# A normalised state kept in DRAM instead of recomputed in the GRU, and a shorter unrolled head of the sums

## What was changed

The normalised tile `hn` is stored to a new DRAM tensor (`dr.hn`) in `relate`, one tile behind x2, and the GRU loads it as its state; GpSimd's two operations a tile are gone, and so are the kept mean and inverse with ScalarE's copy of the mean. VectorE writes `hn` again only once its store two tiles before is done. The loads of the GRU's weight rows come behind the store of the last `hn`. In the sums, the unrolled part of the loop ends at tile 8 (HEAD) instead of 10, and TensorE waits for `red_ready >= t - 1` from tile 8 on, where tiles 8 and 9 waited for `t - HEAD + 1` (1 and 2). The tensor operations of the GRU read the loaded tile behind one semaphore (48) for its three loads.

```diff
-def relate(nc, ins, cst, dr, plan, parts, w_rows, mean, inv):
+def relate(nc, ins, cst, dr, plan, parts, w_rows):
...
         got = [sem(f"got{b}") for b in range(B)]
-        stored, red_stored = ([sem(f"{n}{b}") for b in range(2)] for n in ("stored", "red_stored"))
+        stored, hn_stored, red_stored = ([sem(f"{n}{b}") for b in range(2)] for n in ("stored", "hn_stored", "red_stored"))
         var_ready, std_ready, begun, taken, inverted = (sem("var_ready"), sem("std_ready"), sem("begun"), sem("taken"),
                                                         sem("inverted"))
-        mean_kept = sem("mean_kept")
         normed, hi_ready, rest_ready, lo_ready = sem("normed"), sem("hi_ready"), sem("rest_ready"), sem("lo_ready")
...
-            for t in range(HEAD + 2):
-                step(t, t // 2, t % 2, t if t < HEAD else t % 2)
-            with engine.Fori(HEAD // 2 + 1, NT // 2) as k:
+            for t in range(HEAD):
+                step(t, t // 2, t % 2, t)
+            with engine.Fori(HEAD // 2, NT // 2) as k:
                 for b in range(2):
...
+                def store_normed(u, b):
+                    sp.wait_ge(normed, u + 1)
+                    sp.dma_start(dr.hn[rows(u), :], hn[b % 2][:]).then_inc(hn_stored[b % 2], 16)
+
                 def step(k, b):
...
                     sp.dma_start(dr.x2[rows(t), :], out[b % 2][:]).then_inc(stored[b % 2], 16)
+                    if not early(t - 1):
+                        store_normed(t - 1, b + 1)
...
                 tile_loop(sp, step, n=B, ahead=B, behind=2)
+                store_normed(NT - 1, NT - 1)
                 load_gru_rows(sp, ins, cst, w_rows)
...
                     sp.wait_ge(stored[b], 16 * uses(b))
+                    sp.wait_ge(hn_stored[b], 16 * uses(b))
                     sp.wait_ge(red_stored[b], 16 * uses(b))
...
                         return
-                    pe.wait_ge(red_ready, t - HEAD + 1 if isinstance(t, int) and t < HEAD + 2 else t - 1)
+                    pe.wait_ge(red_ready, t - 1)
                     for s in range(NT):
...
                     norm_root(nc, cst, small[b % 2]).then_inc(std_ready, 1)
-                    nc.scalar.copy(mean[:, bass.ds(t, 1)], small[b % 2][:, 6:7]).then_inc(mean_kept, 1)
...
             def _(dve):
-                def norm_of(u, b):
+                def norm_of(u, use, b):
                     if not early(u - 2):
-                        dve.wait_ge(rest_ready, u - 1)
-                    nc.vector.tensor_scalar(hn[b][:], out[b][:], small[b][:, 6:7], inv[:, bass.ds(u, 1)],
-                                            ALU.subtract, ALU.mult).then_inc(normed, 1)
+                        dve.wait_ge(hn_stored[b], use * 16)
+                    nc.vector.tensor_scalar(hn[b][:], out[b][:], small[b][:, 6:7], small[b][:, 9:10], ALU.subtract,
+                                            ALU.mult).then_inc(normed, 1)
...
                     dve.wait_ge(std_ready, u + 1)
-                    nc.vector.reciprocal(inv[:, bass.ds(u, 1)], small[b][:, 8:9]).then_inc(inverted, 1)
+                    nc.vector.reciprocal(small[b][:, 9:10], small[b][:, 8:9]).then_inc(inverted, 1)
...
                         dve.wait_ge(inverted, t)
-                        norm_of(t - 1, before_d)
-                    if not early(t - 2):
-                        dve.wait_ge(mean_kept, t - 1)
+                        norm_of(t - 1, before_use, before_d)
                     dve.wait_ge(taken, t + 1)
...
                 dve.drain()
-                norm_of(u, d)
+                norm_of(u, use, d)
                 remain(NT - 2, 1 - d)
...
-def gru(nc, ins, cst, dr, w_rows, sums, source, state_mean, state_inv, result, stats):
+def gru(nc, ins, cst, dr, w_rows, sums, states, source, result, stats):
...
-        loaded, before_loaded = ([sem(f"{n}{b}") for b in range(B)] for n in ("loaded", "before_loaded"))
-        state_centred, state_ready = sem("state_centred"), sem("state_ready")
+        loaded = [sem(f"loaded{b}") for b in range(B)]
         turned, xT_ready, product = sem("turned"), sem("xT_ready"), sem("product")
...
                     sp.dma_start(x[b][0][:], sums[rows(t), :]).then_inc(loaded[b], 16)
-                    sp.dma_start(before[b][:], source[rows(t), :]).then_inc(before_loaded[b], 16)
+                    sp.dma_start(x[b][1][:], states[rows(t), :]).then_inc(loaded[b], 16)
+                    sp.dma_start(before[b][:], source[rows(t), :]).then_inc(loaded[b], 16)
...
-                def turn(t, b, loads):
-                    pe.wait_ge(loaded[b], loads * 16)
-                    pe.wait_ge(state_ready, t + 1)
+                def turn(b, loads):
+                    pe.wait_ge(loaded[b], loads * 48)
                     for i in range(2):
...
                     if not past(t + 1):
-                        turn(t + 1, (b + 1) % B, k + 1 + (b + 1) // B)
+                        turn((b + 1) % B, k + 1 + (b + 1) // B)
                     pe.wait_ge(xT_ready, t + 1)
...
-                turn(0, 0, 1)
+                turn(0, 1)
                 loop(pe, step)
...
                     nc.vector.tensor_tensor(hidden[d][:], hidden[d][:], gate[d][:, 0:D], ALU.mult)
-                    dve.wait_ge(state_ready, t + 1)
+                    dve.wait_ge(loaded[b], (k + 1) * 48)
                     nc.vector.tensor_tensor(kept[d][:], gate[d][:, D:2 * D], x[b][1][:], ALU.mult)
...
                 finish(NT - 1, (NT - 1) % 2)
-
-            @block.gpsimd
-            def _(pool):
-                def step(k, b):
-                    t = k * B + b
-                    pool.wait_ge(before_loaded[b], k * 16 + 16)
-                    if not at_start(k):
-                        pool.wait_ge(used, t - (B - 1))
-                    spread = lambda a: a[:, bass.ds(t, 1)].to_broadcast([P, D])
-                    nc.gpsimd.tensor_tensor(x[b][1][:], before[b][:], spread(state_mean), ALU.subtract).then_inc(state_centred, 1)
-                    pool.wait_ge(state_centred, t + 1)
-                    nc.gpsimd.tensor_tensor(x[b][1][:], x[b][1][:], spread(state_inv), ALU.mult).then_inc(state_ready, 1)
-
-                loop(pool, step)
...
     dr.h1, dr.h2 = scratch("h1", NP), scratch("h2", NP)
-    dr.own, dr.red = scratch("own", NP), scratch("red", NP)
+    dr.own, dr.hn, dr.red = scratch("own", NP), scratch("hn", NP), scratch("red", NP)
     dr.packed = nc.dram_tensor("packed", [N_EDGES + 2 * P, 1], I32, kind="Internal").ap()
...
         w_rows = sb("gru_rows", [P, 2, 3 * KD, D])
-        mean2, inv2 = sb("x2_mean", [P, NT]), sb("x2_inv", [P, NT])
         with ExitStack() as graph:
...
                 with nc.sbuf_tensor("parts_rel", [P, NT, 2 * D], F16) as parts:
-                    relate(nc, ins, cst, dr, plan, parts, w_rows, mean2, inv2)
+                    relate(nc, ins, cst, dr, plan, parts, w_rows)
         E1 = ins["L1_ffn_gate_w"].shape[1]
         x3, stats3 = sb("x3", [P, NT, D]), sb("x3_stats", [P, NT, 2])
-        gru(nc, ins, cst, dr, w_rows, dr.red, dr.x2, mean2, inv2, x3, stats3)
+        gru(nc, ins, cst, dr, w_rows, dr.red, dr.hn, dr.x2, x3, stats3)
         with ExitStack() as mix:
```

## What the kernel has to compute

```python
def _layernorm(x, axis=-1, eps=1e-05):
    m = jnp.mean(x, axis=axis, keepdims=True)
    v = jnp.var(x, axis=axis, keepdims=True)
    return (x - m) / jnp.sqrt(v + eps)

def _L1_gnn_ref(h, relvectors, w_ih, w_hh, b_ih, b_hh, edge_src, edge_dst, edge_rel):
    def _gru_cell(x, h, w_ih, w_hh, b_ih, b_hh):
        gi = x @ w_ih.T + b_ih
        gh = h @ w_hh.T + b_hh
        i_r, i_z, i_n = jnp.split(gi, 3, axis=-1)
        h_r, h_z, h_n = jnp.split(gh, 3, axis=-1)
        r = jax.nn.sigmoid(i_r + h_r)
        z = jax.nn.sigmoid(i_z + h_z)
        n = jnp.tanh(i_n + r * h_n)
        return (1.0 - z) * n + z * h
    msg = h[edge_src] + relvectors[edge_rel]
    red = jax.ops.segment_sum(msg, edge_dst, num_segments=h.shape[0])
    return _gru_cell(red, h, w_ih, w_hh, b_ih, b_hh)

x = x + _L0_gnn_ref(_layernorm(x), ...)      # three graph layers
x = x + _L0_ffn_ref(_layernorm(x)[None], ...)[0]   # mixture of 8 experts
x = x + _L1_gnn_ref(_layernorm(x), L1_gnn_relvectors, ..., src, dst, edge_type_16)
x = x + _L1_ffn_ref(_layernorm(x)[None], ...)[0]   # mixture of 16 experts
```

## Baseline

| what | value |
| --- | --- |
| time, median of 3 runs | 1791.57 us (1790.29 to 1794.89) |
| profiled execution, its own time | 1790.29 us |
| its span | 1788.5 us |
| mean granted TensorE clock | 0.887 of full speed |
| PE busy | 1487.1 us (83%) |
| DVE busy | 882.5 us (49%) |
| ACT busy | 484.1 us (27%) |
| POOL busy | 369.8 us (21%) |
| DMA queue q1 | 119.03 MB, 21.1% of 16 engines' span |

### Profiler output for the unedited kernel

One profiled execution on the slowest core, in us unless ns is written; L12 is line 12 of the kernel. 1 busy time (PEld: TensorE's weight loads), 2 busy tenths in 40 slices (PEclk: granted clock), 3 DMA queues, 4 the chain that ended last, 5 costly groups with the idle time before them and its releaser, 6 DMA issues. The chain is left out here.

```text
span 1788.5 us, 34649 instructions
## 1 busy us (share of the span) xinstructions
PE 1487.1 (83%) x8498; PEld 1035.3 (58%) x8499; DVE 882.5 (49%) x2506; ACT 484.1 (27%) x1256; POOL 369.8 (21%) x441
## 2 busy tenths in 40 slices
PE   4795989989998999956999957998997749999920
PEld 3674744456444845535898933445554638999820
DVE  6896832333222467764222248214887442222258
ACT  2564400022000311111444434002222304444421
POOL 3000300012000300012554520001221514555420
PEclk9555999999999999976999979998999559999965
DMA  3000321123111322231224256202110425332444
GB/s 121 0 0 13 108 71 52 48 83 109 51 49 53 127 89 82 82 98 50 92 93 134 92 151 186 69 23 60 47 47 21 158 69 159 117 112 91 133 128 128
DMA packets 127422, 151.85 MB, mean 85 GB/s; under 512 B 16129, under 2 KB 112498, under 8 KB 127058
## 3 DMA queue, kind: packets, MB, share of 16 engines
q1 hardware_dynamic: 115442, 119.03, 21.1%
q0 software_dynamic: 11840, 32.12, 5.9%
q10 hardware_dynamic: 96, 0.20, 0.0%
HBM read 99.84 MB, written 54.65 MB: 86 GB/s over the span
## 5 line engine op out<-in xcount | busy, mean ns | idle before, releaser
L875 PE MATMUL agg_ps<-parts,counts 128*128 128x512 f16 x1875 | 408.8, 379 | 8.7 <-PEq L653 8.0
L875 PEld LDWEIGHTS agg_ps<-parts,counts 128*128 (+1 forms) x1875 | 183.1, 98 | 226.3 <-issue 11.2
L1440 ACT ACTIVATE experts_hT<-experts_ps_h,experts_b_col 128x128 f32<-128x128 f32 x456 | 166.1, 367 | 194.5 <-PE experts_ps_h L1415 168.9
L1423 PE MATMUL experts_ps_y<-experts_rows,experts_hT 128*128 128x256 f32 x688 | 163.4, 380 | 0.0
L1378 POOL DMA_INDIRECT chosen<-experts_y,experts_row x116 | 114.6, 988 | 144.0 <-issue 100.7
L777 POOL TENSOR_TENSOR parts<-proj_rest,lo_scale 128x256 f32 (+2 forms) x75 | 54.5, 727 | 415.0 <-DVE proj_rest L755 415.0
L1367 POOL DMA_INDIRECT experts_fetched<-tokens,experts_index x120 | 116.1, 967 | 95.1 <-ACT experts_x L1444 46.6
L1423 PEld LDWEIGHTS experts_ps_y<-experts_rows,experts_hT 128*128 128x128 f32 x688 | 124.4, 191 | 13.7 <-ACT experts_hT L1440 0.2
L1415 PE MATMUL experts_ps_h<-experts_xT,experts_rows 128*128 128x128 f32 x976 | 122.1, 279 | 9.2 <-issue 8.2
L1464 DVE COPY experts_xT<-experts_ps_x 128x256 f32<-128x256 f32 x114 | 48.4, 425 | 163.7 <-PE experts_ps_x L1404 161.5
L1415 PEld LDWEIGHTS experts_ps_h<-experts_xT,experts_rows 128*128 128x128 f32 x976 | 118.9, 194 | 17.8 <-issue 14.0
(11 more groups left out here) (312 smaller groups left out, 2043.7 us busy)
## 6 DMA issues: line engine op xcount, KB each, us to landing
experts_rows<-in_L_ffn_w SPq DMA_DIRECT2D x32, 512.0 KB, 5.2
gru_rows<-x SPq DMA_DIRECT2D x75, 128.0 KB, 2.1
own<-proj_own SPq DMA_DIRECT2D x75, 128.0 KB, 1.7
gru_rows<-own SPq DMA_DIRECT2D x75, 128.0 KB, 2.1
h<-agg_out SPq DMA_DIRECT2D x50, 128.0 KB, 1.7
gru_rows<-h SPq DMA_DIRECT2D x50, 128.0 KB, 2.0
gru_rows<-chosen SPq DMA_DIRECT2D x50, 128.0 KB, 2.3
combine_y<-chosen SPq DMA_DIRECT2D x50, 128.0 KB, 2.1
```

The lines of the kernel that those rows point to most:

```text
L875: last = nc.tensor.matmul(ps[b][:], cst.counts[:, s, bass.ds(t * P, P)], parts[:, s, :], start=s == 0, stop=s == NT - 1)
L1423: last = nc.tensor.matmul(ps_y[:, 0:D], hT[:, c, :], down[b][:, c, :], start=c == 0, stop=c == KH - 1)
L1440: nc.scalar.activation(hT[:, c, :], ps_h[c][:, 0:P], function, bias=b1_col[:, bass.ds(e * KH + c, 1)]).then_inc(hT_ready, 1)
```

## Forecast, written ahead of the run

VectorE was taken to pace the layer-norm stage at about 2.55 us a tile, TensorE the sums and the GRU. Terms: 8 + 2 + 1.5 + 1.5 - 1 - 1.5 = +10.5 us, so 1802 us, range 1795 to 1810.

## On the chip

Change in run time: +0.69%.

The changed kernel takes 1802.43 us (median of 6 runs, 1801.85 to 1805.88), the kernel before 1790.62 us in the same comparison (1788.06 to 1794.89): +11.8 us, ratio 1.0069, 95% interval 1.0054 to 1.0085. The profiled execution took 1803.43 us, its span is 1801.7 us.

What follows compares the result with a forecast made beforehand.

Steps and rivals of the forecast that it cites:

- The hole: Ahead of the ninth tile of sums: TensorE waits for seven evictions instead of one, 8.0 us idle on the path.
- late weight load: Before the sums: GRU weights start 2 us later, behind the last normalised tile, and can hold up first sum stores; 1.5 us.
- The half clock behind it: Sums, after TensorE's idle stretch: granted clock near 1.2 instead of 2.4 GHz, costing 1.8 to 2.9 us, say 2.
- The extra store a tile: Layer-norm stage: one more 128 KB store a tile, DMA share 0.63, VectorE now waits for it; about 1.5 us.
- What the GRU gives back: GRU and its start: 1 us from GpSimd's work before the first transposes, 1.5 us from VectorE without GpSimd.
- GpSimd's work ahead of the first transposes: Start of the GRU: GpSimd's 1.4 us goes, less the issue of a third load; 1 us given back.
- VectorE's operations that ran long beside GpSimd: GRU: VectorE's add takes 0.65 to 0.70 us beside GpSimd, 0.43 without; TensorE busy 141.94 of 148 us; 1.5 us back.
- its other side: Sums and GRU: stores drain earlier, wait falls to some 4 us, up to 5 us come back; time about 1790 us.

## Afterwards

### Why the prediction was right in the time, and wrong in three of its terms

The forecast was +10.5 us and 1802 us; measured were +11.8 us and 1802.43 us. The main cause of the loss is the wait of TensorE ahead of the ninth sum tile. With that wait and the loop around it put back, and all the rest of the change left in, the kernel took 1791.49 us, 1.0000 of before. With the wait alone put into the kernel before, it took 1799.74 us, 1.0043 of before. With the unrolled part alone put back and the wait kept it took 1803.2 us, so the shape of the loop is no part of it.

**The hole, forecast 8.0 us.** The reasoning was that TensorE, which went from the eight head tiles straight on, would stand until seven of the eight evictions are done, and that VectorE's evictions go in pairs at the pace of their stores. With the wait alone the hole was 7.83 us. In the changed kernel it is 10.32 us, and 9.5 to 9.8 us in three more kernels that have the changed wait and issue the weights behind the last store; what is above 7.8 us comes with the late weight load below. The mechanism and this size were right.

**The half clock behind it, forecast 2 us.** Right. The granted clock was 0.50 from 1137 to 1141 us, that is 1.2 of 2.4 GHz, behind 10.3 us without a matmul, in the middle of which it had fallen. The sums stage grew by 12.7 us, of which 10.3 are the hole, so some 2.3 us are the slow matmuls. TensorE's weight loads, one to a matmul, stood 0.43 us apart at first; later 395 matmuls took 85.00 us, 0.215 us each. The Trainium skill, "TensorE: Matmul & The Clock Gate", "Wait — 56ns, not 53.3ns?", gives 426.7 ns and 215.7 ns from start to start at 512 columns for the two levels; the trace agrees. With the old wait put back into the changed kernel a hole of 1.8 us was left, and the clock stayed at 1.00.

**The late weight load, forecast 1.5 us.** Right mechanism, somewhat too small. The 1.5 MB of GRU weights were issued behind the last normalised tile and stood ahead of the first sum stores: VectorE's wait for the first of these rose from 1.02 to 3.47 us, +2.45; in four more kernels that issue them there it was 2.71 to 3.01 us, so the term is 1.7 to 2.5 us. Issued ahead of the last store they left a wait of 1.51 us and a hole of 8.36 us. The load was issued 5.3 us ahead of the first eviction before and 3.0 us ahead of it now, 2.3 us less; of these the forecast had counted 1.5. With the old wait put back into the changed kernel, the hole that the late load leaves is 1.8 us, ahead of the eleventh tile. So part of this term too is paid because of the wait.

**The extra store a tile, forecast 1.5 us.** Too small, and it named the wrong wait. The layer-norm stage took 74.6 us against 71.7, and 74.1 to 74.7 us in the other kernels that store the state behind the loads. The forecast had VectorE wait for the added store; it waited for that one once, 0.2 us. It waited for the store of x2, which was there before, 11 times, 6.5 us in all, where before it did once, 2.5 us. Both stores ahead of the loads brought the stage to 73.1 us and these waits to 4.9 us; what the rest of the growth is stays open. The step took the term as a share of DMA, which had room (0.63 busy before), without laying the landing of the store beside the moment at which VectorE needs its buffer again.

**What the GRU gives back, forecast 1 + 1.5 us.** GpSimd's work ahead of the first transposes: about right, the stretch from the last eviction to the first gate sum is 1.4 us shorter. VectorE's operations that ran long beside GpSimd: this is the step that failed. 3.9 us came back, not 1.5. The forecast bounded it by how busy TensorE was (141.94 of 148 us) and named up to 5 us only as its other side. That busy time left 6 us of gaps, and a wait that the engine's matmul row does not show: the loads of transposed tiles into TensorE waited 4.2 us for ScalarE before and 0.6 us after. The chain is GpSimd, VectorE, ScalarE, TensorE: the multiply into `gru_kept`, a VectorE operation with both inputs in SBUF, runs long beside GpSimd (a mean of 583 ns before and 418 ns after), so the sum into `gru_cand` is late, so the tanh, and so the copy of the next transposed tile that stands behind it on ScalarE. With GpSimd made busy again on data that nobody needs, the time rose to 1807.67 us, 1.0090 of before where the changed kernel has 1.0069, and these waits to 5.9 us, so it is the company of GpSimd and not its result that cost.

The Trainium skill, "SBUF — State Buffer", "Who interferes with whom", says that a VectorE instruction with two SBUF inputs contends with a GpSimd one that reads SBUF. The trace agrees: of the 25 multiplies into `gru_kept` in the kernel before, the 11 with no GpSimd operation under way took 0.41 to 0.42 us; of the 14 beside one, ten took 0.83 to 0.84 us, and the other four, of which each had begun ahead of the GpSimd operation or within 0.03 us of its start, took 0.41 to 0.42.

`BATCH_NORM_STATS2`, with one input, took 0.43 us in all 25 tiles, 17 of them beside GpSimd. Two inputs are not the whole of it, as the small copy into `x_stats`, with one, took 0.17 us alone and up to 0.61 us beside GpSimd. The additions that take an input from PSUM stayed at 414 to 416 ns but show nothing here: of these 50 in the kernel before, one met a GpSimd operation, for 0.12 us, and none did where GpSimd was made busy again.

The mis-sized terms offset each other: +0.2 to +1.0 us for the weights and +1.4 us for the store, against 2.8 us more from the GRU. That the time was met this closely is partly luck. The time that the forecast gave for its other side does not follow from its own terms: 4 us less of a hole and 3.5 us more from the GRU lead from 1802 to 1794.5 us, or to 1792.5 if the half clock goes too, and not to 1790.

### What to carry to other kernels

When a loop's unrolled head is shortened, look at which wait the absorbed iterations take over: here a wait for one eviction became a wait for seven, 8 us of an engine that sets the pace, and 2 us of half clock behind it. Price an added transfer by when its completion is needed and by what stands behind it in its queue, not by the share of the DMA engines. And where a helper engine leaves, follow the slow-down that it caused through the chain of waits to the engine that sets the pace, weight loads included, before bounding the gain by that engine's busy time.

### What was not expected of the hardware

Moving the state through DRAM instead of working it out again on GpSimd, 3.3 MB written and 3.3 MB read, was, together with the later weight load, worth nothing and cost nothing: with the old wait put back the ratio to before was 1.0000 (0.9989 to 1.0010). And two GpSimd operations a tile, of about 0.6 to 0.7 us each and used by nobody, cost 4 to 5 us over 25 tiles of a stage that TensorE paces (1807.67 us against 1802.43, by the ratios to before 3.8 us).
